# A two-layer graph network with an expert stage: the second layer's dense work taken into the first layer's block loop, with bounds in place of measured maxima as scales

## The chip, the cores and the metric

The kernel runs on one core of a Trainium2 chip, in one launch. Its engines are TensorE (PE in the rows, its weight loads PEld), VectorE (DVE), ScalarE (ACT), GpSimd (POOL) and SyncE (SP, which only starts transfers). Each works through its own instructions in order, and they wait for each other through semaphores. The metric is device time in microseconds, lower is better, as the median of several executions. Rows of a profile come from one execution.

## What is computed

The reference normalizes 6250 rows of 256 numbers, runs two graph convolutions over 206,250 directed edges (100,000 in both directions, and one loop a node), adds the result, and then runs a mixture of eight experts:

```python
def conv(z, W, b):
    h = z @ W
    msg = h[src] * norm[:, None]        # norm = dis[src] * dis[dst], dis = deg ** -0.5
    return segment_sum(msg, dst, n) + b
z = relu(conv(layernorm(x), W1, b1))
z = conv(z, W2, b2)
x = x + z / max(norm(z), 1e-12)
# then: x + sum of the two best of 8 experts, each silu(t w1) * (t w3) w2, of t = layernorm(x)
```

## The kernel before

**Data.** Nodes are cut into blocks of 128: 49 blocks (`NB`), 50 with padding (`NBLK`). The edges are turned into a matrix of counts, 49 x 49 cells of 128 x 128 f16 numbers. A convolution is then, for each block `d` of target nodes, 49 cells times the 49 blocks of scaled rows. To keep precision the rows are held as two f16 numbers, a high and a low half (`parts`), so a block takes 98 matmuls, in seven batches of seven cells (`aggregate`, line 989). `acc` holds the rows in f32, `parts` lies in the memory of the expert weights `w13`.

**Stages.** First the rows are normalized and multiplied by W1, while VectorE and TensorE count the degrees of the nodes (0 to 212 us in the profile). Then the rows are scaled and cut: the largest square of a row is found, a scale is made of it, ScalarE writes each block's high half (line 754, `high_made`) and VectorE the low half (line 1477, `parts_made`). Around this stand the first blocks' prefix chains (`prefix` on TensorE, `keep_prefix` line 732 on ScalarE, `hit` line 1403 on VectorE), which turn sorted edges into ranks and slots. Then comes the loop over layer 1's blocks, the middle stretch, the loop over layer 2's blocks, and the expert stage.

**Layer 1's loop** makes the cells and uses them in the same round. In the round of block `d`, TensorE's order (`rounds`) is, for each batch q from 0 to 6: `build` of the next batch's cells (line 972), for q = 1 to 3 `to_slots` of block d + 1 (line 960), `aggregate` of batch q, and one or two pieces of `prefix` for block d + 2. ScalarE's order (`block_cells`) is, for each q: `take_cells` of the next batch (line 764, PSUM to f16 cells), for q = 3 `keep_slots`, then `keep_prefix`. VectorE's order (`block_hots`): the one-hots of the cells (`cell_hots`, line 1491), `take_sums` of block d - 1 (line 1502), the slot one-hots (line 1432), the values (line 1397), the next block's first cell one-hots, `hit`, `halve`, `window_sum`, `marks`, `rank`. `cell_hots` of unit 0 waits until TensorE has used the same buffer in `build` of batch 5. SyncE stores each batch of cells to memory (line 515).

**The middle stretch.** When all of layer 1 is summed, each block is scaled on VectorE (line 1331), turned on TensorE (line 896), cut by relu with its bias on ScalarE (line 674), multiplied by W2 (line 904), scaled again (line 1336) and squared (line 684). Then the largest square makes a scale, and the fifty blocks are cut into halves as before (lines 754 and 1477). `if_left` is a jump over code for edges that did not fit into the cells; on these inputs nothing is left.

**Layer 2's loop** fetches the stored cells again (line 527, seven transfers of 224 KB a block), and once a block the rows of x (line 539, which waits for `x_used`, that is for VectorE's `residual`, line 1701, two blocks before); after every second block two pieces of expert weights (lines 558 and 559). SyncE issues all of them in order. VectorE takes the sums (`take_sums_late`, line 1687), adds the bias, normalizes, adds x and takes the moments; ScalarE stores the rows to `out`; after each eighth block or so the two best experts are chosen (`choose`, `place`) and GpSimd scatters the rows to the experts' lists. After the loop the rest of w1, w3 and w2 is loaded (lines 583 to 591).

**The expert stage** walks over 106 tiles of 128 rows. The change does not touch it.

Of the kernel before, what the change touches and what calls it, by code (L numbers as in the profile page):

```python
# [39 lines left out]
P = 128  # L40
# [58 lines left out]
W13_DMAS, W2_DMAS = 27, 27  # L99
# [3 lines left out]
UN, XU = 5, 6  # L103


def build(nc, x, src, dst, dst_spans, W1, b1, W2, b2, router, w1, w3, w2, out):
    with ExitStack() as ctx:
# [13 lines left out]
        dis_dram = dram("dis_rows", (NBLK, P))  # L121
# [4 lines left out]
        acc = sb("acc", [P, NBLK, D])  # L126

# [20 lines left out]
        assert behind_small + 2 * D + HELD * ROW <= W2_KEPT * NE * D  # L148
# [45 lines left out]
        parts = cflat[:, 0:PARTS * NBLK * D // 2].bitcast(F16).rearrange("p (q b d) -> p q b d", q=PARTS, b=NBLK)  # L194

# [12 lines left out]
        pair_numbers = fixed_buf(P, BF16).rearrange("p (n t) -> p n t", t=2)  # L208
        code = fixed_buf(TILES)
# [22 lines left out]
        dis_hl = count_buf(LO)  # L232
        dis_bt = count_buf(P)
# [16 lines left out]
        dis_unscaled = sb("dis_unscaled", [P, NBLK])  # L250
        idx_ring = sb("idx_ring", [P, SLOTS, JT], I32)
# [10 lines left out]
        near = tiles2[:, 0:near_cols].bitcast(BF16).rearrange("p (c g s t) -> p c g s t", c=CHUNKS, g=CHUNK // 2 + 1, t=2)  # L262
        dis = sb("dis", [P, NBLK])
# [29 lines left out]

        gr_i = hid[:, 0:GQ * GT * P].bitcast(I32)
# [25 lines left out]
        psDis = ps[:, 6, 0:NBLK]  # L320
# [6 lines left out]
        psScale = ps[:, 6, 0:1]  # L327
        psSum = [ps[:, 6 + r, 0:D] for r in range(2)]

# [6 lines left out]
        spans_loaded = sem("spans_loaded")  # L336
# [10 lines left out]
        bounds_stored = sem("bounds_stored")  # L347
        bounds_loaded = sem("bounds_loaded")
        dis_made = sem("dis_made")
        dis_stored = sem("dis_stored")  # L350
        dis_back = sem("dis_back")
# [37 lines left out]
        left_step = sem("left_step")  # L389
        left_asked = sem("left_asked")  # L390
# [30 lines left out]
        loops_done = sem("loops_done")  # L421
# [22 lines left out]
        out_stored = sem("out_stored")  # L444
# [16 lines left out]
        def acc_block(b):  # L461
            return acc[:, bass.ds(b, 1), :].rearrange("p a d -> p (a d)")

# [17 lines left out]
        def _(sp):  # L481
# [11 lines left out]

            sp.wait_ge(dis_made, 1)
            sp.dma_start(dis_dram.rearrange("b (c n) -> (b c) n", n=LO), dis_hl[0:HI, :]).then_inc(dis_stored, 16)
            sp.wait_ge(dis_stored, 16)
            sp.dma_start(dis_bt[0:NBLK, :], dis_dram).then_inc(dis_back, 16)
# [5 lines left out]
            def store_u(layer):  # L503

                with sp.Fori(0, NBLK // 2, 1) as i:
                    for r in range(2):
                        sp.wait_ge(parts_made, 2 * i + (NBLK * layer + r + 1))
                        sp.dma_start(dram_block(U[layer], NBLK, i, r).rearrange("p (q d) -> p q d", q=PARTS),
                                     parts[:, :, bass.ds(2 * i + r, 1), :].rearrange("p q a d -> p (q a) d")).then_inc(u_stored[r], 16)

            with sp.Fori(0, NB, 1) as d:
                for q in range(BATCHES):

                    sp.wait_ge(cells_ready, BATCHES * d + (q + 3))
                    sp.dma_start(kept_rows(BATCHES * d + q), cells[q].rearrange("p t n -> p (t n)")).then_inc(cells_stored[q], 16)
            with if_left(sp, left_regs):
                sp.dma_start(gr_i[0:GP, :], dst_spans).then_inc(spans_loaded, 16)
                sp.wait_ge(bounds_made, 1)
                sp.dma_start(bounds_dram.rearrange("(p q) c -> p (q c)", q=GQ), gbo[0:GP, :]).then_inc(bounds_stored, 16)
                sp.wait_ge(bounds_stored, 16)  # L520
                sp.dma_start(bounds, bounds_dram.rearrange("(a g) c -> a (g c)", a=1)).then_inc(bounds_loaded, 16)
                store_u(0)
            with if_left(sp, left_regs):
                store_u(1)

# [14 lines left out]

            for q in range(BATCHES):
# [4 lines left out]
            for r in range(2):  # L546
                fetch_x(r, r, first=True)
            fetch_block(1)
            w3_src = w3.rearrange("(k p) n -> p k n", p=P)
            w2_src = w2.rearrange("(c p) n -> p c n", p=HC)  # L550
            turns = (NB - 3) // 2
            w3_piece, w2_piece = (NE * HP - W3_KEPT) // turns, NE * D // 8
            w2_turns = (NHC - W2_KEPT) * 8
# [19 lines left out]
            if w3_left < NE * HP:  # L573
                sp.dma_start(w13[:, 1, KC - 1, w3_left:], w3_src[:, KC - 1, w3_left:]).then_inc(w13_loaded, 16)
            fetch_block(NB - 1)
            sp.wait_ge(x_used, NB - 2)
            sp.dma_start(x_ring[0:TAIL, (NB - 1) % 2], x[LASTB * P:N, :]).then_inc(x_again[(NB - 1) % 2], 16)
            assert W13_DMAS == turns + (w3_left < NE * HP) + 4 and W2_DMAS == w2_turns + W2_KEPT

            sp.wait_ge(cells_used, BATCHES + 2 * NB * BATCHES)  # L580
            w1_src = w1.rearrange("(k p) n -> p k n", p=P)
            for k in range(KC):
                sp.dma_start(w13[:, 0, k], w1_src[:, k]).then_inc(w13_loaded, 16)
# [1349 lines left out]
```

## Time and profile before

| | |
|---|---|
| time, median of 3 runs (lowest to highest) | 2990.11 us (2989.14 to 2997.02) |
| the profiled execution: its time, its span | 2996.9 us, 2994.8 us |
| busy over the span: TensorE, VectorE, ScalarE, GpSimd | 89%, 56%, 32%, 9% |
| the 16 DMA engines | 238.37 MB moved, 80 GB/s mean |

The span runs from the first to the last instruction; the 2.1 us between it and the time lie outside. A busy TensorE is not TensorE at its peak, since its matmuls are pipelined. In the timelines a row stands for one instruction or a few that follow each other; the number in brackets is the engine's idle time before it and what ended it; "issue" there is time in which the engine waited for nothing that the profile shows.

### The profile page before, as it was taken

The numbers are of one execution on the slowest core, as the hardware profiler recorded it, in microseconds if no ns is written. First come the engines' busy times: TensorE is split into PE (matmuls) and PEld (weight loads), VectorE is DVE, ScalarE is ACT, GpSimd is POOL, SyncE is SP. The second block draws the span as 40 slices with busy tenths as digits, with TensorE's granted clock in tenths as the row PEclk, the third lists the DMA queues.
The fourth block names the chain that finished last, engine by engine and source line by source line (L and its number), as shares of the span: only waits on it lengthen the run. The fifth ranks groups of instructions, "written<-read, shape, count | busy, mean of one in ns | idle before, by whom it ended". The sixth has DMA issues, their size and how long they took to land.

```text
span 2994.8 us, 68822 instructions
## 1 busy us (share of the span) xinstructions
PE 2673.9 (89%) x21976; PEld 2163.4 (72%) x21977; DVE 1679.4 (56%) x3568; ACT 959.7 (32%) x1868; POOL 270.0 (9%) x218
## 2 busy tenths in 40 slices
PE   3873999999999999998599999994799999999998
PEld 2862777777777777776498888883577777777776
DVE  9986787787887877875523333334233333333333
ACT  1544444444444444446411111111122222222221
POOL 0000000000000000000001022214011121111112
PEclk9995999999999999999799999996899999999999
DMA  3000211111111111111166576666222122212221
GB/s 117 0 1 10 75 74 70 74 74 70 74 71 73 74 70 74 74 74 47 47 178 187 170 216 196 184 183 228 57 32 32 31 32 34 32 31 32 33 32 25
DMA packets 163866, 238.37 MB, mean 80 GB/s; under 512 B 19867, under 2 KB 159420, under 8 KB 163056
## 3 DMA queue, kind: packets, MB, share of 16 engines
q1 hardware_dynamic: 136026, 203.50, 21.3%
q0 software_dynamic: 20736, 27.32, 5.3%
q10 hardware_dynamic: 7020, 6.40, 0.6%
q8 instruction: 56, 0.92, 0.1%
q14 instruction: 28, 0.23, 0.0%
HBM read 124.74 MB, written 113.06 MB: 79 GB/s over the span
## 4 chain that ended last, share of the span: by engine, by line
PE 66%; DVE 12%; issue 10%; DVEq 2%; DMA 1%; ACT 1%; POOL 1%; ACTq 0%; SPq 0%; POOLq 0%
PE ps L989 24%; PE ps L1143 16%; PE ps L1160 9%; PE ps L960 3%; PE ps L972 3%; PE ps L1152 2%; DVE late L1491 2%; PE ps L950 2%; DVE late L1403 2%; DVE hid L1397 2%; DVE late L1414 2%; DVE late L1432 2%; PE ps L944 1%; PE ps L932 1%; PE ps L904 1%
## 5 line engine op out<-in xcount | busy, mean ns | idle before, releaser
L989 PE MATMUL ps<-w 128*128 128x256 f16 x9604 | 1136.8, 275 | 39.6 <-DVE tick L1655 32.0
L989 PEld LDWEIGHTS ps<-w 128*128 128x128 f16 x9604 | 930.9, 99 | 157.3 <-issue 38.4
L1143 PE MATMUL ps<-w,tiles 128*128 x1696 | 507.8, 452 | 2.9 <-DVE hid L1837 2.2
L1491 DVE TENSOR_TENSOR late<-late,w 128x1792 bf16<-128x1792 bf16 (+1 forms) x392 | 381.6, 986 | 129.9 <-PE ps L972 122.6
L1143 PEld LDWEIGHTS ps<-w,tiles 128*128 128x128 f32 x1696 | 322.1, 190 | 156.2 <-issue 5.6
L764 ACT CAST w<-ps 128x896 f16<-128x896 f32 x343 | 310.7, 906 | 153.5 <-PE ps L972 146.2
L732 ACT ACTIVATE tiles<-ps 128x392 bf16<-128x392 f32 x294 | 186.0, 633 | 456.8 <-PE ps L950 448.8
L1160 PE MATMUL ps<-late,hid 114*128 x1272 | 298.5, 384 | 3.5 <-DVE tiles L1865 3.5
L1837 DVE TENSOR_TENSOR hid<-hid,ps 128x684 f32<-128x684 f32 x106 | 91.9, 867 | 329.9 <-PE ps L1152 293.8
L634 POOL DMA_INDIRECT expert_lists<-late,pos_i x98 | 96.9, 989 | 1987.5 <-PE ps L989 1629.4
L1160 PEld LDWEIGHTS ps<-late,hid 114*128 114x128 f32 x1272 | 232.9, 190 | 35.5 <-issue 4.1
L647 POOL DMA_INDIRECT out_rows<-tiles,token_i x106 | 164.7, 1554 | 731.6 <-issue 728.5
L972 PE MATMUL ps<-late 128*128 128x128 bf16 x2401 | 200.2, 222 | 25.5 <-DVE late L1491 25.5
L1844 DVE COPY hid<-ps 114x768 f32<-114x768 f32 x106 | 101.5, 958 | 211.6 <-PE ps L1160 211.6
L1687 DVE SCALAR_TENSOR_TENSOR acc<-acc,late,ps 128x256 f32<-128x256 f32 x49 | 23.5, 480 | 323.5 <-PE ps L989 323.5
L972 PEld LDWEIGHTS ps<-late 128*128 128x128 bf16 x2401 | 149.6, 97 | 69.9 <-DVE late L1491 36.4
L843 ACT ACTIVATE hid<-ps 128x684 f32<-128x684 f32 x106 | 78.6, 741 | 251.3 <-PE ps L1143 250.7
L1397 DVE TENSOR_TENSOR hid<-w,late 128x1800 bf16<-128x1800 bf16 x98 | 107.0, 1093 | 84.6 <-PE ps L960 83.9
L960 PE MATMUL ps<-hid,late 128*128 128x100 bf16 x1764 | 116.2, 218 | 31.9 <-DVE late L1432 31.9
L843 ACT ACT_TABLE_LOAD x52 | 66.7, 1283 | 241.5 <-PE ps L1143 241.5
L1432 DVE TENSOR_TENSOR late<-late,w 128x1536 bf16<-128x1536 bf16 x147 | 135.7, 951 | 0.1
L880 PE MATMUL ps<-w 128*100 128x64 bf16 x1616 | 96.9, 216 | 40.3 <-DVE w L1304 40.3
(231 smaller groups left out, 2624.2 us busy)
## 6 DMA issues: line engine op xcount, KB each, us to landing
cells<-w SPq DMA_DIRECT2D x343, 224.0 KB, 1.9
w<-cells SPq DMA_DIRECT2D x343, 224.0 KB, 3.2
tiles<-expert_lists SPq DMA_DIRECT2D x106, 130.0 KB, 2.1
w<-in_w SPq DMA_DIRECT2D x3, 2736.0 KB, 15.5
acc<-in_x SPq DMA_DIRECT2D x1, 6144.0 KB
late<-in_x SPq DMA_DIRECT2D x48, 128.0 KB, 2.1
out_rows<-acc ACTq DMA_DIRECT2D x48, 128.0 KB
late<-in_w SPq DMA_DIRECT2D x24, 114.0 KB
```

Source lines behind the costliest of these rows:

```text
L647: pool.indirect_dma_start(out=out, out_offset=bass.IndirectOffsetOnAxis(ap=token_i[:, r:r + 1], axis=0), in_=yb[:, r, 0:D], in_offset=None ...
L732: nc.scalar.activation(near[:, c, :, 0:NB].rearrange("p g s t -> p g t s"), psPrefix.rearrange("p (g t) s -> p g t s", t=2), ACT.Relu).the ...
L764: nc.scalar.copy(cells[q].rearrange("p t n -> p (t n)"), ps[:, 2 * r:2 * r + 2, :].rearrange("p a n -> p (a n)")[:, 0:CELLS * P]).then_inc ...
L843: nc.scalar.activation(s1.rearrange("p (c n) -> p c n", c=2), ps[:, 0:2, 0:HH], ACT.Silu).then_inc(silu_made, 1)
L960: mm = nc.tensor.matmul(psSlot, slot_hot[j][:, t // 2, :, t % 2], values_buf[:, :, n // 2, :, n % 2], start=n == 0, stop=n == WIN - 1, ski ...
L972: mm = nc.tensor.matmul(ps_cell(r, c), cell_hot[q // 2 % 2][0][:, at // 2, :, at % 2], cell_hot[q // 2 % 2][1][:, at // 2, :, at % 2], sta ...
L989: mm = nc.tensor.matmul(psSum[dr], cells[q][:, c], parts[:, part, q * CELLS + c], start=q == 0 and c == 0 and part == 0, stop=q == BATCHES ...
L1143: mm = nc.tensor.matmul(ps[:, 2 * a + c, 0:HH], xT[:, r, k], w13[:, a, k, bass.ds(e * HP + c * HH, HH)], start=k == 0, stop=k == KC - 1)
L1160: mm = nc.tensor.matmul(ps[:, 6, 0:D], hT[0:HC, c, :], w2s[0:HC, c, bass.ds(e * D, D)], start=c == 0, stop=c == NHC - 1)
L1397: v.tensor_tensor(values_buf[:, q], marks_buf, in_pairs(window_ends[:, q], SC), ALU.mult)
L1432: v.tensor_tensor(slot_hot[j], in_pairs(window_ranks[:, j * THIRD:(j + 1) * THIRD], P), number_pairs(THIRD // 2, P), ALU.is_equal).then_in ...
L1491: ins = v.tensor_tensor(cell_hot[u % 2][a][:, 0:cells_of // 2], at.unsqueeze(2).to_broadcast([P, cells_of // 2, P, 2]), pair_numbers.unsqu ...
```

## The change

Layer 1's sums of a block are no longer kept until all blocks are done. In the round of block d, the block d - 1 goes through the whole dense part: ScalarE scales it (`scale_agg`), TensorE turns it (`turn_agg`), ScalarE cuts it by relu (`cut_agg`), TensorE multiplies by W2 (`agg_times`), ScalarE writes the row scaled for the node itself (`keep_product`, first line; SyncE stores it to memory, `store_rest`) and the high half (second line), VectorE the low half (`low2`). The halves of layer 2 (`parts2`) lie over `acc`, so the memory of `w13` is free when layer 2 begins.

The scales are bounds now: from the norms of W1, W2 and b1, the fixed norm of a normalized row, and the largest row of the product with W1, not from layer 2's rows. Layer 1's scale is known before its products' squares, so its cuts are spread over the first prefix chains (`highs` and `lows` in place of one loop over 50 blocks). `dis` is turned on TensorE directly and no longer goes through memory.

In layer 2 the row for the node itself is fetched back (`fetch_rest`) and added to the sums; the result rows lie in a ring of four (`z_ring`). All of w1 and a part of w3's first half are loaded in pieces in layer 2's loop, with the pieces that were loaded there before.

ScalarE, new functions and their places in `block_cells(d, ...)`, for each q:

```diff
+            def scale_agg(b):
+                gate(act, sums_taken, b + 3)
+                gate(act, agg_turned, b + 1)
+                nc.scalar.activation(z_now, acc_block(b), ACT.Copy, scale=dis_unscaled[:, bass.ds(b, 1)]).then_inc(agg_scaled, 1)
+            def cut_agg(b, r):
+                gate(act, agg_turned, b + 2)
+                gate(act, agg_times_w, b + 1)
+                for k in range(KC):
+                    ins = nc.scalar.activation(zT_now[:, k], psT_now[r][:, k], ACT.Relu, bias=b1col[:, k:k + 1])
+                ins.then_inc(agg_cut, 1)
+            def keep_product(b, r, stores):
+                gate(act, agg_times_w, b + 2)
+                gate(act, rest_scaled, b + 1)
+                gate(act, rest_stored[r], stores * 16 + 16)
+                nc.scalar.activation(rest_now[r], psM_now[r], ACT.Copy, scale=rest_scale[:, bass.ds(b, 1)]).then_inc(rest_made, 1)
+                nc.scalar.activation(half2(0, b), psM_now[r], ACT.Copy, scale=scale2[:, bass.ds(b, 1)]).then_inc(high2_made, 1)
                     if q + 1 < BATCHES:
                         take_cells(d, q + 1, (dr + q + 1) % 2, first)
                     elif not last:
                         take_cells(d + 1, 0, 1 - dr, False)
+                    if q == 0 and not first:
+                        scale_agg(d - 1)
+                    if q == 2 and not first:
+                        cut_agg(d - 1, 1 - dr)
+                    if q == 4 and not first:
+                        keep_product(d - 1, 1 - dr, stores)
                     if q == 3 and slots_of_next:
                         keep_slots(d + 1, 1 - dr, first)
                     if bucket and q < 5:
                         for c in ((0,), (1,), (2,), (3, 4), (5,))[q]:
                             keep_prefix(d + 2, c)
```

TensorE, in `rounds(d, ...)`, for each q behind `build`, `to_slots` and `prefix` (`turn_agg` is two f32 transposes of `z_now`, `agg_times` two f32 matmuls with W2, 256 columns wide):

```diff
                     aggregate(q, BATCHES * d + q, d, dr)
+                    if q == 1 and not first:
+                        turn_agg(d - 1, 1 - dr)
+                    if q == 3 and not first:
+                        agg_times(d - 1, 1 - dr)
                     if bucket and q < 5:
                         prefix(d + 2, (0, 1, 2, 4, 5)[q])
```

VectorE, in `block_hots(d, ...)`, and its two new functions:

```diff
                 cell_hots(d, dr, 1, 1)
                 if not first:
                     take_sums(d - 1, 1 - dr)
+                    scale_rest(d - 1)
...
                 if not last:
                     cell_hots(d + 1, 1 - dr, 0, 1)
+                if not first:
+                    low2(d - 1, 1 - dr)
                 if bucket:
                     hit(d + 2)
...
+            def scale_rest(d):
+                one = bass.ds(d, 1)
+                v.scalar_tensor_tensor(rest_scale[:, one], loops[:, one], 1.0, scale2[:, one], ALU.add, ALU.mult).then_inc(rest_scaled, 1)
+            def low2(b, r):
+                gate(dve, high2_made, b + 1)
+                v.scalar_tensor_tensor(half2(1, b), psM_now[r], scale2[:, bass.ds(b, 1)], half2(0, b), ALU.mult, ALU.subtract).then_inc(parts2_made, 1)
```

ScalarE ahead of layer 1's loop (VectorE makes `lows(0, 14)` before `hit(0)`, `lows(14, 12)` behind the squares, and `lows(26, 24)` before `hit(1)`):

```diff
+            act.wait_ge(scale_made, 1)
+            highs(0, 2)
+            for c in range(CHUNKS):
+                keep_prefix(0, c, first=True)
+                highs(2 + 2 * c, 2)
+            highs(14, 8)
+            keep_slots(0, 0, first=True)
+            for c in range(CHUNKS):
+                highs(22 + 4 * c, 4)
+                keep_prefix(1, c)
+            highs(46, NBLK - 46)
```

SyncE in layer 1's loop and behind it (`store_rest` waits for `rest_made`):

```diff
+                    if q == 5 and not first:
+                        store_rest(d - 1, 1 - dr)
+            store_rest(NB - 1, (NB - 1) % 2)
             with if_left(sp, left_regs):
...
             for q in range(BATCHES):
                 sp.wait_ge(cells_stored[q], 16 * NB)
                 sp.wait_ge(cells_used, q + 1 + NB * BATCHES)
                 fetch_cells(0, q)
```

SyncE in layer 2's loop, and what `some_weights` issues besides its two pieces:

```diff
                         fetch_block(2 * k + (2 * first + r + 2))
                         fetch_x(2 * k + (2 * first + r + 2), r)
+                        fetch_rest(2 * k + (2 * first + r + 2), r)
                     some_weights(k + first, c, k)
...
+                sp.dma_start(w13[:, 0, :, bass.ds(w1_piece * k, w1_piece)], w1_src[:, :, bass.ds(w1_piece * k, w1_piece)]).then_inc(w13_loaded, 16)
+                sp.dma_start(w13[:, 1, 0, bass.ds(first_piece * k, first_piece)], w3_src[:, 0, bass.ds(first_piece * k, first_piece)]).then_inc(w13_loaded, 16)
```

TensorE's waits ahead of layer 2, batch by batch, and VectorE's `take_sums_late`:

```diff
-            pe.wait_ge(parts_made, NBLK * 2)
-            pe.wait_ge(graph_over, 1)
+                    if d == 0:
+                        pe.wait_ge(parts2_made, 2 + max((q + 1) * CELLS, NB - 1))
...
-                v.scalar_tensor_tensor(acc[:, b], acc[:, b], column(scaled_loops, b), psSum[b % 2], ALU.mult, ALU.add).then_inc(sums_taken, 1)
+                dve.wait_ge(rest_back[b % 2], 16 * (b // 2 + 1))
+                if b >= ZR:
+                    dve.wait_ge(out_stored[b % ZR], 16 * (b // ZR))
+                v.tensor_tensor(z_row(b), rest_back_ring[:, b % 2], psSum[(b + 1) % 2], ALU.add).then_inc(sums_taken, 1)
```

The middle stretch's loops over 50 blocks (`scale`, `turn`, `turned`, `times_w`, `times_dis`, `squares` of layer 1's result, the second maximum and the second set of cuts) are removed.

## Rows read from the trace of the kernel before

**Rows 1.** The page's first line.
```profile
span 2994.8 us, 68822 instructions
```

**Rows 2.** Windows of three stages (span, busy us, clock, DMA share, GB/s).
```profile
300.00:1320.00 1020.00, 958.94 (x10125) 773.76 (x10124) 807.92 (x1105) 474.58 (x690) 0.00 (x0) 0.98 0.20 73
...
1364.00:1472.00 108.00, 65.27 (x303) 46.78 (x303) 65.65 (x160) 73.30 (x251) 0.00 (x0) 0.83 0.05 16
...
1472.00:2047.00 575.00, 558.30 (x5123) 500.07 (x5123) 181.30 (x868) 82.50 (x298) 78.13 (x80) 0.99 0.63 185
```

**Rows 3.** Timeline of TensorE in one layer-1 block (start, us, last: idle before).
```profile
713.80 0.58 PE L972 MATMUL ps<-late 128*128 128x128 bf16 x7 [0.73 <-DVE late L1491]
...
715.06 0.76 PE L960 MATMUL ps<-hid,late 128*128 128x100 bf16 x12 [0.68 <-DVE late L1432]
...
725.30 0.58 PE L972 MATMUL ps<-late 128*128 128x128 bf16 x7
```

**Rows 4.** Timeline of VectorE over the two blocks around that block.
```profile
700.54 1.10 DVE L1397 TENSOR_TENSOR hid<-w,late 128x1800 bf16<-128x1800 bf16 x1 [1.59 <-PE ps L960]
...
726.04 1.09 DVE L1491 TENSOR_TENSOR late<-late,w 128x1792 bf16<-128x1792 bf16 x1 [2.37 <-PE ps L972]
...
729.05 1.09 DVE L1403 TENSOR_TENSOR late<-tiles,w 128x1800 bf16<-128x1800 bf16 x1
...
744.18 1.10 DVE L1397 TENSOR_TENSOR hid<-w,late 128x1800 bf16<-128x1800 bf16 x1 [1.61 <-PE ps L960]
```

**Rows 5.** Chain that ended last (start, us, what): turns and products.
```profile
1375.22 0.44 PE ps L896 x2
...
1375.66 0.88 PE ps L904 x4
...
1512.20 0.22 PE ps L1087 x2
```

**Rows 6.** Timeline of VectorE ahead of layer 1's loop.
```profile
232.28 1.10 DVE L1403 TENSOR_TENSOR late<-tiles,w 128x1800 bf16<-128x1800 bf16 x1
...
272.39 2.50 DVE L1477 SCALAR_TENSOR_TENSOR w<-acc,late,w  x5 [0.38 <-issue]
...
288.06 1.09 DVE L1403 TENSOR_TENSOR late<-tiles,w 128x1800 bf16<-128x1800 bf16 x1 [6.75 <-ACT tiles L732]
```

**Rows 7.** Timelines, three shapes that the change uses again (ScalarE, VectorE).
```profile
210.73 0.35 ACT L692 COPY acc<-ps 128x256 f32<-128x256 f32 x1
...
741.72 0.15 DVE L1508 SCALAR_TENSOR_TENSOR late<-late  x1
...
1373.16 0.63 ACT L674 ACTIVATE tiles<-ps,b1col 128x128 f32<-128x128 f32 x2 [2.31 <-PE ps L896]
```

**Rows 8.** Timeline of ScalarE in the block of rows 3.
```profile
726.17 0.91 ACT L764 CAST w<-ps 128x896 f16<-128x896 f32 x1
...
728.11 0.63 ACT L732 ACTIVATE tiles<-ps 128x392 bf16<-128x392 f32 x1 [1.04 <-PE ps L950]
```

**Rows 9.** Timelines of VectorE and TensorE at both ends of the middle stretch.
```profile
1363.72 0.48 DVE L1502 SCALAR_TENSOR_TENSOR acc<-acc,late,ps 128x256 f32<-128x256 f32 x1 [7.57 <-PE ps L989]
...
1368.90 0.35 DVE L1331 TENSOR_SCALAR tiles<-acc,dis_unscaled 128x256 f32<-128x256 f32 x1 [3.15 <-issue]
...
1472.39 17.87 PE L989 MATMUL ps<-w 128*128 128x256 f16 x149 [31.96 <-DVE tick L1655]
```

**Rows 10.** Layer 2: TensorE's waits; SyncE's timeline; line 527's landings.
```profile
PE ps L989 <- DMA w<-cells: 7.3, 5, 3.3
...
1669.37 0.34 SPq L539 DMA_DIRECT2D late<-in_x  x1
...
1671.34 7.68 SPq L527 DMA_DIRECT2D w<-cells  x7
...
DMA to landing us min/median/max: 2.4/3.2/7.9
```

**Rows 11.** Chain that ended last, ahead of the expert stage.
```profile
2103.01 10.77 DMA tiles<-expert_lists
```

More of the change, by code:

```diff
@@ L443, in build @@
         gates_now = sem("gates_now")
-        out_stored = sem("out_stored")
+        out_stored = [sem(f"out_stored{r}") for r in range(ZR)]
         def held_at(b):
@@ new lines, in _ @@
+            take_cells(0, 0, 0, True)
+            block_cells(0, 0, 0, first=True)
+            with act.Fori(0, (NB - 3) // 2, 1) as i:
+                block_cells(2 * i + 1, 1, i)
+                block_cells(2 * i + 2, 0, i)
+            block_cells(NB - 2, 1, (NB - 3) // 2, bucket=False)
+            block_cells(NB - 1, 0, (NB - 3) // 2, bucket=False, slots_of_next=False, last=True)
+            scale_agg(NB - 1)
+            cut_agg(NB - 1, 0)
+            keep_product(NB - 1, 0, (NB - 1) // 2)
@@ new lines, in to_slots @@
+            def to_slots(b, j, first=False):
+                pe.wait_ge(slot_hots_made, 3 * b + (j + 1))
+                if j == 0 and not first:
+                    pe.wait_ge(slots_kept, b)
+                for t in range(THIRD):
+                    n = j * THIRD + t
+                    mm = nc.tensor.matmul(psSlot, slot_hot[j][:, t // 2, :, t % 2], values_buf[:, :, n // 2, :, n % 2],
+                                          start=n == 0, stop=n == WIN - 1, skip_group_check=True)
+                mm.then_inc(slots_summed, 1)
@@ new lines, in _ @@
+            for c in range(CHUNKS):
+                prefix(0, c, first=True)
+            pe.wait_ge(tops_made, 1)
+            nc.tensor.transpose(psTop, left_col[:], ident[:]).then_inc(tops_turned, 1)
+            for j in range(3):
+                to_slots(0, j, first=True)
+            for c in range(CHUNKS):
+                prefix(1, c)
+            pe.wait_ge(product_out, 2 + NBLK)
+            build(0, 0, 0)
+            pe.wait_ge(top_made, 1)
+            nc.tensor.matmul(psScale, ones[0:1, :], top_row[:, 0:1], start=True, stop=True).then_inc(top_spread, 1)
@@ new lines, in _ @@
+            v.memset(near, float(P))
+            dve.wait_ge(starts_made, 1)
+            then(v.tensor_scalar(start_row, psStart, float((TILES - WIN) * P), None, ALU.min))
+            then(v.tensor_copy(window_i[:], start_row))
+            then(v.tensor_scalar(window_i[:], window_i[:], 7, None, ALU.logical_shift_right))
+            dve.wait_ge(dis_turned, 1)
+            for side in range(2):
+                here = slice(side * LO, (side + 1) * LO)
+                last = v.tensor_copy(dis[here], psDis[here].rearrange("p (b t) -> p b t", t=2)[:, :, side])
@@ new lines, in _ @@
+            for j in range(3):
+                slot_hots(0, j, first=True)
+            dve.wait_ge(squares_summed, 2 + NBLK)
+            for _ in range(2):
+                then(v.tensor_tensor(tmp[:], tmp[:], dis[:], ALU.mult))
+            v.tensor_reduce(left_col[:], tmp[:], AX, ALU.max).then_inc(tops_made, 1)
+            lows(14, 12)
+            cell_hots(0, 0, 0, 0, first=True)
+            cell_hots(0, 0, 0, 1, first=True)
+            ends(1, window1)
+            values(1, 0)
+            values(1, 1)
```

1186 lines of the change are left out of this document (614 added, 572 removed).

## The prediction

> **What bounds the kernel now.** I read the page first (the span [rows 1]), then the windows by stage, then the chain of waits, then the timelines of each engine inside one block of each stage.
>
> The windows show three stages that the change touches [rows 2]. In the layer-1 loop TensorE is busy 94% of the time at a granted clock of 0.98 (of 2.4 GHz), VectorE 79%, ScalarE 47%. In the stretch between the layers (108.0 us) no engine is full: TensorE 60%, VectorE 61%, ScalarE 68%, at a mean granted clock of 0.83. In layer 2 TensorE is busy 97% and the DMA engines 63%.
>
> The stage shares hide what sets the pace of the layer-1 loop. In the timelines TensorE pauses twice a block, 0.73 and 0.68 us, each time for VectorE [rows 3], and VectorE pauses twice, 1.59 and 2.37 us, each time for TensorE [rows 4]. So the loop is one ring, which two engines run in turns. TensorE goes without a gap from `to_slots(d+1, 0)` at 715.06 to the end of `build(q=5)` at 725.30 + 0.58 = 725.88: 10.8 us. That build frees the one-hots that `cell_hots(d+1, 0, 0)` overwrites at 726.04, and from there VectorE goes without a gap through values, one-hots, `hit`, ranks, `take_sums` and the first slot one-hots, which release `to_slots` again: the rest of a turn. A turn is (744.18 - 700.54) / 2 = 21.82 us [rows 4]. Work put on either arc lengthens the turn in full; only work in the four pauses is free.
>
> **The change, part by part.**
>
> *The layer-1 loop.* Every block after the first (48 of them) gets the second layer's dense work of the block before it. I place each piece in the ring.
>
> On TensorE `turn_agg` stands behind `aggregate(1)` and `agg_times` behind `aggregate(3)`. Both lie between `to_slots(0)` and `build(5)`, so on TensorE's arc. Two f32 turns take 0.22 us between f16 matmuls in layer 2, and 0.44 us where they stood after a wait; the two f32 products with a 256-wide result take 0.88 us [rows 5]. Their inputs should be there, so I take the 0.22: 1.10 us (1.32 with the wait).
>
> On VectorE `low2` stands between the next block's one-hots and `hit` (729.05 [rows 4]), and `scale_rest` right behind `take_sums`: both on VectorE's arc. Line 1477, the same operation, makes five in 2.50 us [rows 6], so `low2` costs 0.50. Line 1508, the same as `scale_rest`, takes 0.15, part of it beside its neighbour [rows 7]: 0.10. Together 0.60 us (0.45 to 0.65).
>
> On ScalarE there are five more operations: `scale_agg`, two of `cut_agg`, two of `keep_product`, by line 692's 0.35 and line 674's 0.63 for two [rows 7] some 1.7 us. ScalarE is off the ring as long as its pauses take them. The tightest place is between line 764 (`take_cells(5)`, 726.17, 0.91) and line 732 (the last `keep_prefix`, 728.11), where ScalarE idles 1.04 us [rows 8] and `keep_product` puts 2 x 0.35 = 0.70. `scale_agg` makes ScalarE wait for `take_sums`, and the `keep_prefix(0)` queued behind it is late by about a microsecond; the `prefix(1)` that reads it comes a whole aggregate later. I cost ScalarE at nothing; without that cover, see the second rival. The additional store on SyncE (one a block, 128 KB) and its wait on `rest_made` sit behind the store of q = 5, in a stage where the DMA engines are 20% busy [rows 2]: nothing.
>
> Sum: 1.10 + 0.60 = 1.70 us a block, x 48 = **+82 us** (1.5 to 1.97 each: +72 to +95).
>
> *Between the layers.* The old stretch runs from the end of the last `take_sums`, 1363.72 + 0.48 = 1364.2, to layer 2's first matmul at 1472.39 [rows 9]: 108.2 us. All fifty turns, products, squares, the maximum, the scales and the fifty cuts go. What stays is one block's tail: scale 0.35, turn 0.44, cut 0.63, product 0.88, copy 0.35 [rows 5, 7], with five handoffs at an estimated 0.1: 3.2 us. Then SyncE, which has to store that last block first, jumps over the `if_left` code, and only then fetches block 0's cells; before, those fetches were issued at the start of the stretch and hidden in it. VectorE's idle time of 3.15 us put down to "issue", behind its own jump [rows 9], is the nearest row for the jump (0 to 5.4 us, by TensorE's pause in the same place). One landing of cells is 3.2 us, median [rows 10]. New stretch 3.2 + 3.2 + 3.2 = 9.6 us. **-98 us** (-94 to -102).
> The Trainium skill, "Runtime: NRT & Kernel Launch", section "Instruction fetch mechanics", says that a taken branch to code outside the fetched window stalls for a fetch from memory. The 3.15 us of idle time agrees; by that rule the jump can't be free, and without one the saving would be 101.
>
> *Ahead of layer 1's loop.* The old order makes all fifty cuts (2.50 us for five [rows 6]) in one stretch, with block 1's prefix chain waiting behind ScalarE's share; so VectorE begins block 0's `hit` at 232.28 and block 1's at 288.06, 55.8 us later. With the bound known in advance, 14 of the cuts move under block 0's prefixes, and ScalarE's cuts and block 1's prefixes run under VectorE's other 36. VectorE then works through: 36 x 0.50 = 18.0, block 0's hits, ranks and slot one-hots as before (7.8), and an estimated 7.5 for pairs, values, one-hots and the maximum: 33.3 us. Block 0's `hit` itself comes some 3 us later, for the three sizes of the weights, the second copy of `dis` and the scales, which now precede the windows; five small steps between the first block and the loop cost 1.3. 55.8 - 33.3 - 3 - 1.3 = 18; I take **-17 us** (-12 to -21). The removed trip of `dis` through memory was hidden: its turn stood behind six prefix chunks.
>
> *Layer 2.* Per block a fetch of the kept row (128 KB); per two blocks a piece of w1 (243 KB, an estimate from 237 columns) and of w3 (41 KB, 80 columns): 95 more issues on SyncE. TensorE now waits for cells 5 times, 7.3 us in all [rows 10], each behind a router group, where the wait for `x_used` holds SyncE's queue. From the x fetch at 1669.37 to the first cells at 1671.34 SyncE issues three transfers, 0.66 us each [rows 10]; in such a block there are now three more, +1.97 us, with 412 KB more ahead of the cells, 2.2 us at the stage's 185 GB/s [rows 2]. In the five waiting places that adds between 0.66 (one issue) and 4.2 us each; in the other 18 double blocks 0 to 1 us. 5 x 2.0 + 18 x 0.15 = **+13 us** (+3 to +39). The work on VectorE only changes its operands, and the ring of four result rows is stored long before it is used again: nothing.
>
> *Before the experts.* 6.5 MB of weights are in place earlier, but the last chain there is a tile load of 10.77 us [rows 11] behind w2, whose place stays: **0** (-4 to +3).
>
> Sum: 82 - 98 - 17 + 13 = -20 us. Against the profiled execution, 2996.9 us (span 2994.8 [rows 1]), that is 2976.9. That execution is 6.8 us above the median of the runs, 2990.11; the forecast in terms of the median is **2970 us**, own range 2950 to 2990.
>
> **The rivals.**
> 1. *The loop absorbs it.* For: each block has 1.41 us of pauses on TensorE and 3.96 on VectorE [rows 3, 4], more than the work added. Against: the pauses lie where neither addition stands. At half the price 2929; at none 2888.
> 2. *A new wait in the ring* (the other side). ScalarE runs in order; if `keep_product` waits for the product or takes longer than the 1.04 us pause [rows 8], `low2` waits for it, then `hit`, and the ring pays once a block. The point that decides: 20 us more, 0.42 a block, use the gain up, and from 29, 0.6 a block, it is slower beyond the measurement; at 0.8 it is 2970 + 38 = 3008. For: five additional handoffs a block between four in-order engines. Against: the cover worked out above.
> 3. *Layer 2 runs short of cells.* All 23 double blocks pay the 1.97 us of issue, not five: 45 instead of 13, 3002; half of that 2986. For: 63% DMA share before any of it. Against: the median landing of 3.2 us leaves room in a block of 575 / 49 = 11.7 us [rows 2, 10]. The Trainium skill, "DMA: Bandwidth & Descriptors", section "Specifications", wants at least 512 bytes a run, below which the engine reads, modifies and writes; the w3 piece has 320. By that rule its 23 pieces would cost perhaps double, an estimated 0.5 us each and 11 in all; no run here shows it.
> 4. *The stretch doesn't close*: layer 2 still starts late, since block 0's cells come behind the last store and a slow jump; 10 us more, 2980.
>
> **How the numbers follow.** Forecast 0.62, rival 1 0.08, rival 2 0.15, rival 3 0.12, rival 4 0.03. What the measurement can tell from no change is 0.3%, 9 us: below 2981 is faster, above 2999 slower. The forecast's range is faster but for a tail (0.56 faster, 0.06 same); rival 1 faster; rival 2 0.05 same, 0.10 slower; rival 3 0.08 same, 0.04 slower; rival 4 faster or same. Together 0.66 faster, 0.20 same, 0.14 slower. The range reaches from the loop at half its price, 2932, to just past the line of slower, 3003; outside lie a free loop and the worse halves of rivals 2 and 3.
>
> **What would show it.** Right: a turn of the loop of 23.5 us, with VectorE's two pauses as before and longer by TensorE's 1.1 us of insertions between them; layer 2's first matmul some 10 us behind the last `take_sums`; block 1's `hit` near 270; TensorE's waits for cells near 20 us in layer 2. Wrong: a turn near 21.8 (rival 1); one above 24.3 with VectorE idle ahead of `low2` or line 1403's successor (rival 2); waits for cells in every second block (rival 3). The prediction falls first with the 1.70: each 0.1 us there is 4.8 us.

## The result, and the profile after

The changed kernel takes 2977.36 us (median of 5, 2972.01 to 2983.46), the kernel before, on the same chip, 2992.22 us: a ratio of 0.9946, 95% interval 0.9926 to 0.9967. It is faster by 0.5%. The forecast was 2970 us, between 2932 and 3003.

The first line of the page after the change:
```profile
span 2976.7 us, 68312 instructions
```
Windows of the layer-1 loop, the stretch between the layers and layer 2 (columns as in [rows 2]):
```profile
300.00:1400.00 1100.00, 1016.70 (x10388) 820.38 (x10388) 829.07 (x1197) 543.96 (x920) 0.00 (x0) 0.97 0.20 73
1434.00:1444.00 10.00, 2.54 (x7) 1.44 (x8) 1.41 (x7) 1.97 (x5) 0.00 (x0) 0.59 0.26 75
1444.00:2030.00 586.00, 561.82 (x5123) 501.95 (x5123) 177.81 (x866) 82.43 (x297) 78.13 (x80) 0.99 0.69 206
```
The middle stretch shrank from 108 us [rows 2] to 10, and the loop takes longer. Measured between the same instructions in both traces (the first one-hots of block 0's round, the last `take_sums`, layer 2's first and last groups of matmuls):

| stage | before, us | after, us | difference | forecast |
|---|---|---|---|---|
| up to block 0's round | 292.51 | 271.90 | -20.6 | -17 |
| layer-1 loop | 1071.21 | 1161.85 | +90.6 | +82 |
| between the layers | 108.67 | 10.22 | -98.5 | -98 |
| layer 2 | 569.42 | 580.93 | +11.5 | +13 |
| after it | 952.99 | 951.80 | -1.2 | 0 |
| span | 2994.8 | 2976.7 | -18.1 | -20 |

The timeline of VectorE over one turn after the change (where [rows 4] shows two):
```profile
718.19 1.10 DVE L1549 TENSOR_TENSOR hid<-w,late 128x1800 bf16<-128x1800 bf16 x1 [2.42 <-PE ps L1089]
...
722.53 1.09 DVE L1597 TENSOR_TENSOR late<-late,w 128x1792 bf16<-128x1792 bf16 x1 [3.24 <-PE ps L1101]
...
725.54 0.48 DVE L1617 SCALAR_TENSOR_TENSOR acc<-ps,scale,acc 128x256 f32 x1
725.94 1.09 DVE L1555 TENSOR_TENSOR late<-tiles,w 128x1800 bf16<-128x1800 bf16 x1
...
741.76 1.10 DVE L1549 TENSOR_TENSOR hid<-w,late 128x1800 bf16<-128x1800 bf16 x1 [1.81 <-PE ps L1089]
```
The turn is 741.76 - 718.19 = 23.57 us. VectorE's second pause is 3.24 us where it was 2.37 [rows 4], longer by the 0.87 us of `agg_times`. `low2` (L1617) starts without a wait and delays `hit` by 0.40.

The timeline of TensorE in the turn before that one:
```profile
706.27 0.31 PE L1061 MATMUL ps<-w,less_upper 128*128 128x294 bf16 x1 [0.55 <-DVE w L1531]
...
707.61 0.58 PE L1101 MATMUL ps<-late 128*128 128x128 bf16 x7 [0.30 <-DVE late L1597]
708.94 1.18 PE L1089 MATMUL ps<-hid,late 128*128 128x100 bf16 x12 [0.74 <-DVE late L1584]
709.93 2.84 PE L1119 MATMUL ps<-w 128*128 128x256 f16 x14
```
Windows ahead of the last line, within it and behind it (the granted clock is third from the right):
```profile
704.00:708.00 4.00, 3.15 (x33) 2.22 (x30) 3.85 (x9) 0.91 (x1) 0.00 (x0) 1.00 0.31 115
709.00:712.00 3.00, 3.00 (x22) 2.43 (x23) 3.00 (x4) 1.02 (x2) 0.00 (x0) 0.50 0.21 76
713.00:717.00 4.00, 4.00 (x47) 3.13 (x46) 1.94 (x5) 2.07 (x4) 0.00 (x0) 1.00 0.15 56
```
Behind its waits for VectorE, TensorE runs about 3 us at half the clock (1.2 of 2.4 GHz): fourteen matmuls take 2.84 us here, 1.69 elsewhere. Such a turn is 1.3 to 1.6 us longer. I call it a stretched turn, the others clean. Of the turns 6 to 45 of the loop, 10 of 40 were stretched before (mean turn 22.19 us; every fourth turn is stretched) and 15 of 40 after (23.89). The prediction, which read two clean turns, had none of this.

The timeline at the end of the loop, all engines:
```profile
1433.75 0.48 DVE L1607 SCALAR_TENSOR_TENSOR acc<-acc,late,ps 128x256 f32<-128x256 f32 x1 [2.63 <-PE ps L1119]
...
1436.36 2.07 PE L1136 MATMUL ps<-late,tiles 128*128 128x256 f32 x4 [0.90 <-ACT tiles L858]
...
1439.24 0.35 SPq L563 DMA_DIRECT2D rest_rows<-tiles  x1
...
1440.67 4.10 SPq L602 DMA_DIRECT2D w<-cells  x7
1443.26 0.06 DVE L1823 MEMSET tick<- 128x1 f32 x1 [3.04 <-issue]
...
1443.97 2.29 PE L1119 MATMUL ps<-acc,w 128*128 128x256 f16 x10 [5.54 <-DMA w<-cells]
```
One block's tail, SyncE's store and jump, and one landing: 9.74 us from the end of `take_sums` to layer 2's first matmul.

### The profile page after: what moved, and what is told of

It reads as the page before. It is cut to its first block, busy times and chain, and to the rows that moved or that the text cites. A ratio compares the mean times of both kernels' runs of the same rounds, so it can differ in the third digit from the quotient of the medians.

```text
span 2976.7 us, 68312 instructions
## 1 busy us (share of the span) xinstructions
PE 2681.0 (90%) x21969; PEld 2174.8 (73%) x21970; DVE 1631.7 (55%) x3515; ACT 961.7 (32%) x1869; POOL 270.0 (9%) x218
## 4 chain that ended last, share of the span: by engine, by line
PE 71%; DVE 13%; issue 9%; DVEq 2%; ACT 2%; DMA 1%; SPq 1%; POOL 1%; POOLq 0%; ACTq 0%
PE ps L1119 27%; PE ps L1305 16%; PE ps L1322 10%; PE ps L1089 3%; PE ps L1101 3%; PE ps L1314 2%; PE ps L1079 2%; DVE late L1566 2%; DVE late L1555 2%; DVE late L1584 2%; PE ps L1073 2%; PE ps L1136 1%; PE ps L1061 1%; ACT tiles L807 1%; DVE w L1466 1%
## 5 line engine op out<-in xcount | busy, mean ns | idle before, releaser
L1119 PE MATMUL ps<-w 128*128 128x256 f16 x4802 | 601.5, 279 | 9.4 <-issue 9.4
L1119 PE MATMUL ps<-acc,w 128*128 128x256 f16 x4802 | 546.9, 275 | 21.1 <-DMA w<-cells 21.1
L1119 PEld LDWEIGHTS ps<-acc,w 128*128 128x128 f16 x4802 | 473.0, 99 | 79.2 <-DMA w<-cells 16.0
L1119 PEld LDWEIGHTS ps<-w 128*128 128x128 f16 x4802 | 464.1, 100 | 74.9 <-issue 16.1
L1858 DVE TENSOR_TENSOR late<-w,ps 128x256 f32<-128x256 f32 x49 | 20.6, 420 | 338.1 <-PE ps L1119 338.1
```

The source lines that it names most:

```text
L1119: mm = nc.tensor.matmul(psSum[dr], cells[q][:, c], of[:, part, q * CELLS + c], start=q == 0 and c == 0 and part == 0, stop=q == BATCHES - ...
```

## The experiments

**Work on TensorE's part of the ring, and in its pause.** First, the products twice where they stand:
```diff
 def agg_times(b, r):            # behind aggregate(3)
+    for again in range(2):
         for k in range(KC):
             mm = nc.tensor.matmul(psM_now[r], zT_now[:, k], gw[:, 1, k], ...)
```


> The two matmuls of agg_times are issued twice in the same place, behind aggregate(3), into the same sums, so the output is the same. Theory (this place lies on TensorE's part of the ring, work there is paid in full): 4 more passes at the pitch of 0.87 us that the trace of the changed kernel shows, in 47 blocks, +41 us: about 3018 us, turns of the loop near 24.4 to 24.8 us where they are 23.9. Rival A (the loop absorbs such work; the turn grew for another reason): 2978 to 2985. Rival B (a lower granted clock, not the work, made the loop longer: of eight turns three hold a stretch at half clock): the added work moves those stretches about, anything from 2975 to 3040, with the turns without such a stretch unchanged at 23.1 to 23.6.

Then the same second copy, two steps later:
```diff
 if q == 3 and not first:
     agg_times(d - 1, 1 - dr)
+if q == 5 and not first:
+    pe.wait_ge(parts2_made, d + 2)
+    for k in range(KC):
+        nc.tensor.matmul(psM_now[1 - dr], zT_now[:, k], gw[:, 1, k], ...)
```


> The same two matmuls are issued a second time, but behind aggregate(5), where TensorE has passed the build that VectorE waits for and stands idle for some 2.0 us before the next slot one-hots (0.54 + 0.73 + 0.74); they wait for low2, and the output is the same. Theory (work in TensorE's pause is free): within 6 us of the changed kernel, 2973 to 2985, and the idle times before prefix 0, build(1) and to_slots(0) shrink from 2.0 to about 1.1 us a block. Rival A (TensorE is busy enough that each us counts wherever it is put): +41 us, about 3018. Rival B (the granted clock falls more often with a busier engine): +5 to +15 us, with more than three stretches at half clock in eight turns.

Behind aggregate(3): 3011.04 us (ratio 1.005, 1.0032 to 1.0067). Clean turns alternate between 24.01 and 24.44 us where the changed kernel has 23.14 and 23.57: exactly the 0.87 a turn of the theory. The total rose by less than 41, since only 8 of 40 turns were stretched instead of 15.

Behind aggregate(5): 2954.45 us (0.9853, 0.983 to 0.9875), *faster* than the changed kernel, which does less work. VectorE's timeline with this filler, `take_sums` of successive turns:
```profile
652.08 0.47 DVE L1611 SCALAR_TENSOR_TENSOR acc<-acc,late,ps 128x256 f32 x1
...
675.65 0.47 DVE L1611 SCALAR_TENSOR_TENSOR acc<-acc,late,ps 128x256 f32 x1
...
698.79 0.47 DVE L1611 SCALAR_TENSOR_TENSOR acc<-acc,late,ps 128x256 f32 x1
```
A window of the loop:
```profile
400.00:1300.00 900.00, 858.05 (x8874) 703.87 (x8874) 691.12 (x1000) 457.67 (x775) 0.00 (x0) 1.00 0.20 74
```
The turns are 23.57 and 23.14, the clean turns of the changed kernel to the hundredth, so work in the pause is free. And not one of the 40 is stretched. From first to last `take_sums` that is 1110.14 us where the changed kernel has 1133.63: the half-clock stretches cost 23.5 us. No theory had this.

**The kernel before with the same filler.**
```diff
+if layer == 0 and q == 5 and not first:      # in the kernel before
+    pe.wait_ge(sums_taken, d + 2)
+    for k in range(KC):
+        nc.tensor.matmul(ps[:, 7 - dr, D:2 * D], gw[:, 0, k, 0:P], gw[:, 1, k], ...)
```


> The kernel before, with two f32 matmuls of agg_times' size put behind aggregate(5) of each layer-1 block, into the half of the other sum's bank that nothing reads; they add work alone. Theory (such a filler is free in TensorE's pause and takes away the half-clock stretches, of which the kernel before has one in four turns at 1.1 us): all turns at 21.6 and 22.0 us, -10 to -13 us: 2980 to 2986 us. Rival A (the stretches of the kernel before have another cause, or the filler is not free): 2990 to 3035 us.

2978.32 us (0.9939, 0.9924 to 0.9955); no stretched turn, all turns 21.60 and 22.03, and 1033.09 us from first to last `take_sums` instead of 1048.91: 15.8 us. So two wasted matmuls a block give the kernel before about as much as the whole change gives (0.9939 and 0.9946). With the filler in both kernels, the change adds 1110.14 - 1033.09 = 77.0 us to the 48 turns; the clock adds 23.5 - 15.8 = 7.7.

**How much filler.** The second copy cut to 64, then to 128 of its 256 columns.

> As the run with the times twice, the second copy behind aggregate(5), but of 64 columns alone instead of 256: a quarter of the filler, about 0.22 us. Theory (the half-clock stretches follow the length of TensorE's pause): a pause of 1.8 us instead of 2.0 leaves most of them, 2970 to 2979 us, with one to three stretches in eight turns. Rival (the filler did it by its place or its kind, f32 work right behind aggregate(5), not by the idle time that it took): no stretches, 2952 to 2957 us.

> The second copy of the times behind aggregate(5) cut to 128 columns, half of the filler, about 0.44 us; between the quarter (three half-clock stretches in eight turns) and the whole (none). Theory (the stretches follow how long TensorE pauses in a turn): fewer than three in eight turns but not none, mean turn 23.4 to 23.8 us. Rival (a step between quarter and whole, with nothing in between): three in eight or none.

The quarter: 2982.14 us (0.9959, 0.9942 to 0.9975), 14 of 40 turns stretched. The half: 2979.1 in its one run, 13 of 40. Neither is distinguishable from the changed kernel's 15. TensorE's timeline, the quarter first:
```profile
652.26 0.33 PE L1160 MATMUL ps<-late,tiles 128*128 128x64 f32 x2
...
652.66 0.57 PE L1101 MATMUL ps<-late 128*128 128x128 bf16 x7
```
```profile
649.20 0.39 PE L1160 MATMUL ps<-late,tiles 128*128 128x128 f32 x2
...
649.65 0.57 PE L1101 MATMUL ps<-late 128*128 128x128 bf16 x7
```
A quarter of the columns took 0.40 us, not the 0.22 that I expected, and a half 0.45; the whole takes 0.87. So both runs stand near half of the filler's time. There the stretches have not fallen by half, so they do not fade in proportion to it. The quarter has the same place and kind as the whole and takes none away, so place and kind alone don't explain the whole's effect. Between 0.45 and 0.87 us nothing was tried.

**VectorE's part of the ring.** On top of the filler behind aggregate(5), `low2` twice, the first copy into the next block's place:
```diff
+v.scalar_tensor_tensor(half2(1, b + 1), psM_now[r], scale2[..b..], half2(0, b), ...)
 v.scalar_tensor_tensor(half2(1, b), psM_now[r], scale2[..b..], half2(0, b), ...)
```


> The kernel with the times twice (second copy behind aggregate(5), whose turns were all 23.14 and 23.57 us, mean 23.36), and low2 issued twice: the first copy goes to the next block's place, which the next low2 overwrites, so the output is the same. Theory (VectorE's part of the ring is paid in full, as TensorE's is): +0.40 us a turn, the pitch of low2 in the trace, so a mean turn of 23.76 us, and 47 blocks of it +19 us on that kernel's profiled 2956.3 us span: about 2975. Rival (only TensorE's part is paid): turns of 23.36 us, 2956.

Clean turns of 23.53 and 23.96: +0.39, so VectorE's part is paid in full too. But 4 of 40 turns are stretched again, though no work of TensorE was changed, only its waits (table below); the one run took 2983.53 us, its span is 2981.3, 25 above the other's, where 19 were expected.

Then `low2` moved into VectorE's pause, right behind the first `values`, with `keep_product` before prefix 4 is kept:

> keep_product follows agg_times before prefix 4 is kept, and low2 stands right behind the first values, where VectorE waits 3.24 us for the build; turn and times stay. Theory (low2 lies on VectorE's part of the ring and costs its pitch of 0.40 us there, nothing in the pause): clean turns 22.95 us instead of 23.36, -18 us in 47 blocks: 2956 to 2962 us with the half-clock stretches as they are, down to 2935 where they go too. Rival A (VectorE's place in the ring has slack; TensorE's part alone sets the turn): clean turns 23.3 to 23.4, 2976 to 2980. Rival B (high2 is not ready: ScalarE's two products now stand before prefix 4 and delay hit): clean turns longer than 23.4, 2980 to 3000.

2979.25 us (0.9946, 0.993 to 0.9962): no gain. Timelines of VectorE and of ScalarE:
```profile
646.67 0.49 DVE L1619 SCALAR_TENSOR_TENSOR acc<-ps,scale,acc 128x256 f32 x1 [3.47 <-ACT acc L867]
647.07 1.08 DVE L1599 TENSOR_TENSOR late<-late,w 128x1792 bf16<-128x1792 bf16 x1
...
645.53 0.47 ACT L866 ACTIVATE tiles<-ps,rest_scale 128x256 f32<-128x256 f32 x1 [2.17 <-PE ps L1138]
645.90 0.47 ACT L867 ACTIVATE acc<-ps,scale 128x256 f32 x1
```
`agg_times` comes so late on TensorE's part that the high half is ready only at 645.90 + 0.47 = 646.37. The build that VectorE waited for ends at 646.28; the one-hots, which could have followed it at once, begin at 647.07 behind `low2`, some 0.6 us later, and win back the 0.40 that `low2` no longer takes further on. Clean turns 23.36 and 23.73, in the mean 0.19 longer: rival B by the turns. The time is rival A's, since 10 turns of 40 instead of 15 are stretched.

**Turn and products moved.** `turn_agg` to just before the next slots, `agg_times` behind aggregate(5), `low2` behind the next block's last one-hots:
```diff
+if q == 1 and not first:
+    turn_agg(d - 1, 1 - dr)
 if slots_of_next and 1 <= q <= 3:
     to_slots(d + 1, q - 1)
 ...
-if q == 3 and not first:
+if q == 5 and not first:
     agg_times(d - 1, 1 - dr)
```


> turn_agg stands just before the next block's first to_slots and agg_times behind aggregate(5); keep_product follows in step 5, low2 behind the last one-hots of the next block, store_rest one store later. Theory: both leave TensorE's part of the ring and cost nothing in the pause, 0.22 + 0.87 = 1.09 us in 47 blocks, -51 us: about 2928 us, and turns without a stretch at half clock near 22.3 us (0.40 us of low2 stays on VectorE's part). Rival A (a new wait: low2 now ends just before aggregate(0) of the next block, which waits for it, and this delays prefix 0 and the builds behind it): half or less of the gain, 2950 to 2978. Rival B (half-clock stretches eat it, as they ate part of the change's gain): 2935 to 2950 with clean turns at 22.3.

2955.51 us (0.9861, 0.984 to 0.9881). Clean turns 22.81 and 23.30: -0.30 a turn, not -1.09; 8 of 40 stretched. Timelines of VectorE and TensorE:
```profile
648.83 0.48 DVE L1617 SCALAR_TENSOR_TENSOR acc<-ps,scale,acc 128x256 f32 x1 [0.54 <-ACT acc L867]
...
653.99 0.44 PE L1128 MATMUL ps<-ident,tiles 128*128 128x128 f32 x2 [0.61 <-ACT tiles L851]
654.27 0.75 PE L1089 MATMUL ps<-hid,late 128*128 128x100 bf16 x12
```
Two new waits took most of the gain. The turn waits for `scale_agg` on ScalarE (0.61), so the slots start 0.20 us behind their one-hots instead of 0.06, and VectorE's two pauses shrink by 0.94 us instead of 1.09. And `low2` now waits 0.54 to 0.58 us for its high half. That leaves 0.38; the last 0.08 of the difference I did not find. Rival A held, by other waits than the one it named.

**SyncE's order in layer 2.**
```diff
 fetch_block(d)
-fetch_x(d, r)
 fetch_rest(d, r)
+if r == 1:
+    some_weights(k + first, c, k)
+fetch_x(d, r)
-some_weights(k + first, c, k)
```


> Layer 2 alone: SyncE issues the rest rows and the weight pieces of a turn ahead of the x rows, which wait for x_used. Theory (the five waits for cells, 15.6 us together, come where DVE's choice of experts makes x_used late and the rest and four weight pieces stand queued behind the x rows, 3 to 4 us of issue each time): these waits fall to 0 to 1 us each, -10 to -15 us: about 2965 us. Rival A (the weight pieces' bytes on the rings delay the cells, whatever the order of issue): waits as before, 2975 to 2981. Rival B (VectorE's choice holds layer 2 up anyway, the feed waits only stand beside it): cell waits gone but the time within 4 us of 2978.

2954.96 us (0.9857, 0.9836 to 0.9878). Timelines of SyncE in one of the five places, first the changed kernel, then this one:
```profile
1600.27 0.35 SPq L614 DMA_DIRECT2D late<-in_x  x1
1600.79 0.35 SPq L620 DMA_DIRECT2D w<-rest_rows  x1
...
1603.06 1.82 SPq L647 DMA_DIRECT2D w<-in_w  x1
1605.55 4.04 SPq L602 DMA_DIRECT2D w<-cells  x7
```
```profile
1593.60 0.34 SPq L647 DMA_DIRECT2D w<-in_w  x1
1599.30 0.35 SPq L614 DMA_DIRECT2D late<-in_x  x1
1600.31 4.66 SPq L602 DMA_DIRECT2D w<-cells  x7
```
The x fetch waits for `x_used` either way; the cells follow it by 5.28 us in the one and by 1.01 in the other. All five waits for cells are gone, with the same bytes moved, and layer 2 takes 559.63 us: 21.3 less than after the change, and less than before it (569.42). TensorE's waits for cells in layer 2, first the changed kernel, then this one:
```profile
PE ps L1119 <- DMA w<-cells: 21.1, 6, 5.5
```
```profile
PE ps L1120 <- DMA w<-cells: 5.5, 1, 5.5
```
The first wait, 5.5 us, is the one between the layers; the other five were 15.6 us. Most of the other 5.7 is the clock: behind three of the five waits the changed kernel runs at half clock for a while, and a group of 56 matmuls takes longer than elsewhere in the layer:
```profile
1608.61 7.96 PE L1119 MATMUL ps<-acc,w 128*128 128x256 f16 x56 [3.44 <-DMA w<-cells]
...
2018.57 6.27 PE L1119 MATMUL ps<-acc,w 128*128 128x256 f16 x56
```
Three such groups (7.94 to 7.96 us) make 5.0. The mean granted clock from 1609 to 1614 us is 0.66 in the changed kernel; in this one, from 1608 to 1613 us, it is 1.00.

**Everything in the pauses.** The turn behind aggregate(5) of the next round, the products one round later, just before `to_slots` and in the bank that `take_sums` has just read, `low2` ahead of `values`, and SyncE's new order:
```diff
+if q == 1 and not (first or second):
+    agg_times(d - 2, 1 - dr, taken=1)     # waits for take_sums(d - 1)
 if slots_of_next and 1 <= q <= 3:
     to_slots(d + 1, q - 1)
 ...
+if q == 5 and not first:
+    turn_agg(d - 1, 1 - dr)
```


> The turn stands in step 5 of the next block's round (the pause after the build that VectorE waits for), agg_times in the round after that, just before to_slots and in the other sum's bank, which take_sums has just read; low2 stands before values, where VectorE waits 1.8 us a turn; the order of SyncE's issues in layer 2 is that of the kernel with the pieces ahead of the x rows. Theory (two arcs; work in the pauses is free; the half-clock stretches come with TensorE's pause): turn and times 1.09 us and low2 0.40 us leave the ring, a clean turn falls from 23.36 to 21.9 to 22.0 us, TensorE's idle time per turn falls from 2.0 to about 0.6 us and the half-clock stretches go, together -1.9 to -2.0 us in 46 blocks, about -90 us; layer 2 -21 us as measured; the last block's tail +1 to +2 us: 2865 us, between 2855 and 2880. Rival A (a new wait, as with the turn before to_slots: the times wait for take_sums and delay the slots): clean turns 22.3 or more, 2885 to 2910. Rival B (the half-clock stretches stay at three in eight turns): clean turns 21.9 but 2885 to 2895.

2868.15 us, 3 us beside the theory: a ratio of 0.9575 (0.9561 to 0.9589) to the kernel before. TensorE's timeline in one turn:
```profile
643.39 0.38 PE L1138 MATMUL ps<-ident,tiles 128*128 128x128 f32 x2
...
649.33 0.59 PE L1109 MATMUL ps<-late 128*128 128x128 bf16 x7 [0.71 <-DVE late L1613]
649.81 1.10 PE L1148 MATMUL ps<-late,tiles 128*128 128x256 f32 x4
650.75 0.74 PE L1097 MATMUL ps<-hid,late 128*128 128x100 bf16 x12
```
Turn and products stand where TensorE used to wait; one wait a turn is left, and none of the 40 turns is stretched. They are 21.75 and 22.17 us: 1.40 of the 1.49 us is back. From first to last `take_sums` it is 1042.02 us, 91.6 less than in the changed kernel.

## Why the prediction was right or wrong, point by point

**The ring, and rival 1.** Right. Work on either arc costs its pitch (+0.87 and +0.39 in the runs that doubled it), work in the pauses nothing. The loop absorbed none of it.

**The loop, +82.** It came to +90.6, from three parts. The work itself is 77.0: in the steady clean turns 1.54 us, not 1.70 (48 of them make 73.9; the rest lies in the first turn, which stays stretched with the filler, and in the last ones). TensorE's 1.10 was right (0.22 + 0.87); `low2` was mis-sized, 0.50 from [rows 6] where its pitch is 0.40, and `scale_rest` is 0.07, not 0.10. The clock adds 7.7, which no term covered. And block 0 adds 5.9, of which 1.3 had been put ahead of the loop:
```profile
272.11 0.17 ACT L748 ACTIVATE limits<-ps 128x1 f32<-128x1 f32 x1 [8.14 <-DVE tick L1724]
...
273.22 3.14 PE L1119 MATMUL ps<-w 128*128 128x256 f16 x14 [9.41 <-issue]
...
282.24 0.69 DVE L1597 TENSOR_TENSOR late<-late,w 128x1024 bf16<-128x1024 bf16 x1 [3.79 <-PE ps L1101]
```
VectorE waits 3.79 us for TensorE there. TensorE's first aggregate starts 1.32 us behind the round's first one-hots (271.90); before it started at 289.11, 3.40 us ahead of them (292.51). What holds it up is a new square root for layer 2's scale (L748): it stands on ScalarE ahead of block 0's first cells, and ScalarE waits 8.14 us for VectorE to ask for it. The prediction had no term for this wait. That the mean turn rose by 23.89 - 22.19 = 1.70 us, the very number of the forecast, is two errors that cancel, and so luck. (A slip beside it: the range's lower end, 2932, is called the loop at half its price, which by rival 1 is 2929.)

**Between the layers, -98.** Right in sum (-98.5), wrong in parts, by two errors of 1.8 us that cancel. The tail takes 5.0 us to the store's issue, not 3.2, mostly because `agg_times` runs at half clock (2.07 instead of 0.88). From there to the first fetch of cells SyncE needs 1.43, not 3.2: the row of VectorE's 3.15 [rows 9] was no measure of SyncE's jump. The landing is 3.3, as forecast. The Trainium skill, "Runtime: NRT & Kernel Launch", section "Instruction fetch mechanics", gives a stall to every taken branch out of the fetched window. VectorE's 3.04 us of "issue" at 1443.26 agrees; SyncE's jump costs at most about 1.1 us behind the store's own issue.

**Ahead of the loop, -17.** It was -20.6:
```profile
236.82 1.09 DVE L1555 TENSOR_TENSOR late<-tiles,w 128x1800 bf16<-128x1800 bf16 x1
...
257.97 9.57 DVE L1623 SCALAR_TENSOR_TENSOR w<-acc,late,w 128x256 f16<-128x256 f32 x24
267.46 1.08 DVE L1555 TENSOR_TENSOR late<-tiles,w 128x1800 bf16<-128x1800 bf16 x1
```
The first `hit` is 4.5 us later than in [rows 6] (forecast 3), the second comes 30.6 us behind it (forecast 33.3): a cut is 0.40 us (9.57 / 24), not the 0.50 that it took in the old loop, the price that was also put on `low2`.

**Layer 2, +13, and rival 3.** Measured +11.5. The five waits stayed five, and grew from 7.3 us to 15.6; no other double block pays, so rival 3 was wrong. Part of the price is the clock behind these waits, which the term left out. The mechanism, transfers queued behind the wait for `x_used`, is the one that the reordering removed. The term missed what it implied: an issue order without that queue was worth more than the forecast loss. The Trainium skill, "DMA: Bandwidth & Descriptors", section "Specifications", speaks against the 320-byte runs of the w3 piece; these are still moved in the reordered kernel, where no wait for cells remains after the first, so no time here is shown to come from them.

**Rival 2** did not happen in the changed kernel (`low2` and `hit` without a wait), but it is what happened when pieces were moved by halves: a wait of 0.54 us for `keep_product` in the one run, some 0.6 us lost to it in the other.

**The sum.** The loop came out 8.6 us above its term and the other stages together 6.8 below theirs, so that the span fell by 18.1 us where 20 were forecast. The ring, the closed stretch and the layer-2 queue are shown; that the sum is so close is in part luck.

**What stays open: the clock.** For each kernel, clean turns, stretched turns of 40, and TensorE's waits in the window 400 to 1300 us divided by its turns. They are all for VectorE, but for 0.61 us for ScalarE in the kernel with turn and products moved; waits under 0.15 us are not counted:

| kernel | clean turns, us | stretched | TensorE's waits a turn, us |
|---|---|---|---|
| all in the pauses | 21.75, 22.17 | 0 | 0.50 |
| before + filler | 21.60, 22.03 | 0 | 0.68 |
| after + filler | 23.14, 23.57 | 0 | 1.02 |
| before | 21.60, 22.03 | 10 | 1.21 |
| after + filler, `low2` twice | 23.53, 23.96 | 4 | 1.23 |
| after + half, quarter filler | 23.14, 23.57 | 13, 14 | 1.23 |
| turn, products moved | 22.81, 23.30 | 8 | 1.41 |
| products twice behind step 3 | 24.01, 24.44 | 8 | 1.76 |
| after | 23.14, 23.57 | 15 | 1.76 |
| `low2` in the pause | 23.36, 23.73 | 10 | 1.95 |

The three kernels whose TensorE waits least have no stretched turn; among the others the waits don't order the counts. In the changed kernel the same waits, of the same lengths, stand ahead of slots that start a stretch (517.8 us) and of slots that start none (471.1 us): 0.55, 0.30 and 0.74 us. That a long enough filler in the pause takes the stretches away was shown twice, on both kernels; what sets their number is not settled.

## What to carry to other kernels

When two engines run a loop in turns, place added work by the gaps in each engine's timeline, and follow every handoff of the moved piece: moved by halves it met a new wait each time; moved whole, with the queue's new order, it brought 2977 us to 2868. Price added work by the distance from one start to the next in a run of such work, not by a single duration. Look for turns that differ in length before reading a price off one of them. And on an in-order queue, put the transfer that waits for a late semaphore behind those that wait for nothing.

## What the runs showed of the hardware that was not expected

TensorE's granted clock falls to half although no single wait of it in the steady turns is longer than 0.8 us, and useless matmuls can pay for themselves: from first to last `take_sums`, two a block gained 23.5 us after the change (1133.63 to 1110.14) and 15.8 us before it (1048.91 to 1033.09). The Trainium skill, "TensorE: Matmul & The Clock Gate", section "A second HAM failure mode: psum-queue depth-cycling", tells of a kernel whose short idle times between groups of matmuls make the clock go up and down; this loop's 0.55, 0.30 and 0.74 us ahead of the clock's 0.50 agree, though clean turns have such waits too.
